# VectorE 32x32 transposes in place of TensorE transposes in a fused recommendation model

**Profiler page.** One profiled execution on the slowest core, in us unless ns is written; L12 is line 12 of the kernel. 1 busy time (PEld: TensorE's weight loads), 2 busy tenths in 40 slices (PEclk: granted clock), 3 DMA queues, 4 the chain that ended last, 5 costly groups with the idle time before them and its releaser, 6 DMA issues.

```text
span 158.3 us, 6816 instructions
## 1 busy us (share of the span) xinstructions
PE 147.1 (93%) x3084; PEld 89.3 (56%) x3084; DVE 41.2 (26%) x141; ACT 43.7 (28%) x104; POOL 101.0 (64%) x118
## 2 busy tenths in 40 slices
PE   6699976899999999999999999999999999999970
PEld 2133443556565756575666566656665666666540
DVE  3130032124232423242223213231414141414030
ACT  3030132423231324122323232323232323232103
POOL 6777777777777777777777777777777776000000
PEclk9999999999999999999999999999999999999998
DMA  4999994212222221222212121222222121000000
GB/s 84 436 399 397 394 389 124 56 50 57 63 53 55 54 56 50 59 65 55 51 54 54 57 61 56 54 54 50 59 63 55 51 54 54 17 4 6 4 0 1
DMA packets 4972, 14.85 MB, mean 94 GB/s; under 512 B 2128, under 2 KB 2128, under 8 KB 4304
## 3 DMA queue, kind: packets, MB, share of 16 engines
q0 software_dynamic: 3328, 6.82, 16.4%
q1 hardware_dynamic: 1328, 6.94, 11.6%
q10 hardware_dynamic: 288, 0.66, 1.1%
HBM read 14.41 MB, written 0.00 MB: 91 GB/s over the span
## 4 chain that ended last, share of the span: by engine, by line
PE 88%; DMA 4%; ACT 3%; issue 2%; DVE 1%; SPq 0%; ACTq 0%; DVEq 0%
PE l L373 37%; PE l L456 13%; PE em L357 8%; PE zb L417 8%; PE l L394 5%; PE rr L446 4%; DMA bot_a<-in_bot_first 4%; PE rr L437 3%; PE l L427 3%; PE ht L467 2%; ACT zs L258 2%; PE zb L387 1%; PE em L380 1%; PE zb L400 1%; ACT L274 1%
## 5 line engine op out<-in xcount | busy, mean ns | idle before, releaser
L216 POOL DMA_INDIRECT rows<-in_emb,idx_all x104 | 98.5, 947 | 31.9 <-issue 31.4
L373 PE MATMUL l<-w,h_t 128*32 128x256 f32 x1024 | 71.2, 383 | 0.1
L373 PEld LDWEIGHTS l<-w,h_t 128*32 128x32 f32 x1024 | 30.3, 109 | 13.2 <-issue 2.7
L456 PE MATMUL l<-w0z,r 126*32 126x256 f32 (+1 forms) x384 | 23.7, 379 | 0.4 <-DVE r L344 0.4
L327 DVE COPY vecs<-em 128x256 f32<-128x256 f32 x16 | 6.8, 427 | 47.9 <-PE em L357 47.9
L268 ACT ACTIVATE h<-l 128x256 f32<-128x256 f32 x16 | 6.1, 384 | 41.0 <-PE l L456 41.0
L357 PE MATMUL em<-ident,rows 128*128 128x128 f32 x104 | 17.4, 281 | 0.0
L258 ACT ACTIVATE zs<-zb 128x208 f32<-128x208 f32 x16 | 8.9, 557 | 29.2 <-PE zb L417 29.2
L456 PEld LDWEIGHTS l<-w0z,r 126*32 126x32 f32 (+1 forms) x384 | 11.1, 109 | 10.0 <-DVE r L344 3.9
L417 PEld LDWEIGHTS zb<-vecs 128*32 128x32 f32 x1024 | 13.3, 109 | 4.9 <-issue 1.3
L357 PEld LDWEIGHTS em<-ident,rows 128*128 128x128 f32 x104 | 11.7, 141 | 7.2 <-issue 7.2
(11 more groups left out here) (54 smaller groups left out, 83.2 us busy)
## 6 DMA issues: line engine op xcount, KB each, us to landing
w<-in_top_w_t SPq DMA_DIRECT2D x4, 1024.0 KB, 16.5
rows<-in_emb,idx_all POOLq DMA_INDIRECT x104, 4.6
w0z<-in_top_w0z_t SPq DMA_DIRECT2D x1, 1536.0 KB, 10.3
bot_c<-in_bot_rest ACTq DMA_DIRECT2D x1, 640.0 KB, 5.8
w0x<-in_top_w0x_t SPq DMA_DIRECT2D x1, 512.0 KB, 6.4
bot_a<-in_bot_first SPq DMA_DIRECT2D x1, 320.0 KB, 5.6
rest<-in_top_rest SPq DMA_DIRECT2D x1, 256.5 KB, 20.3
idx_raw<-in_idx SPq DMA_DIRECT2D x1, 52.0 KB, 1.9
```

The source lines that it names most:

```text
L216: nc.gpsimd.indirect_dma_start(rows[:, c, :], None, emb, bass.IndirectOffsetOnAxis(idx_all[:, c:c + 1], 0))\
L373: last = nc.tensor.matmul(l1[m % 2][n * Q:(n + 1) * Q, 0:NJ], h0_t[m % 2][:, i, j, :], w1[:, c, n * NJ:(n + 1) * NJ], start=(at == 0), sto ...
L456: last = nc.tensor.matmul(l0[j * Q:(j + 1) * Q, 0:NJ], r[0:k, c, :, :], w0z[0:k, c, j * NJ:(j + 1) * NJ], start=False, stop=(c == FC - 1))
```

**Old kernel.**

- median of 3 runs: 160.07 us (159.12 to 163.39)
- the profiled execution, its device time: 160.21 us
- its span in the profile: 158.3 us
- busy: TensorE, weight loads: 147.1, 89.3 us
- busy: VectorE, ScalarE, GpSimd: 41.2, 43.7, 101.0 us
- moved by DMA: 14.85 MB

**Reference program.**

```python
x = relu(dense_x @ bot_w0.T + bot_b0); x = relu(x @ bot_w1.T + bot_b1); x = relu(x @ bot_w2.T + bot_b2)
ly = vmap(lambda W, idx: W[idx])(emb_W, lS_i)               # 26 tables of 12500 x 128
T = concatenate([x[:, None, :], transpose(ly, (1, 0, 2))], axis=1)   # 512 x 27 x 128
Z = einsum('bid,bjd->bij', T, T)
R = concatenate([x, Z[:, _LI, _LJ]], axis=1)                # 128 + 351 = 479
z = relu(R @ top_w0.T + top_b0); z = relu(z @ top_w1.T + top_b1)
p = sigmoid(z @ top_w2.T + top_b2)
```

**Change tried.**

- VectorE gets two transposes a block, each on independent 32x32 squares. The first replaces the feat copies, rb and the copy to r: it reads the four ra groups of the bank rr (128x128) and writes r, 128 partitions, with four (c) sets of 32 columns of which three are used. The second replaces ht and ScalarE's copy: it reads h0 (128x256, SBUF) and writes h0_t (SBUF). The rows of w0z and w1 are reordered on the host to fit, and RA_GROUPS becomes a list of ten places so that each 32-partition group has at most 32 columns.
- The part of rr that no matmul writes is set to 1.0 once, which also gives the bias row (ONE).
- Layer 1 of block m-1 is placed wholly in block m: chunks 0 to 2 ahead of z, 3 and 4 after the x part, 5 after ra, 6 and 7 after the pair part. The two em groups of a block follow each other.
- `dot(m - 1)` now stands behind the second transpose in VectorE's program.
- ScalarE's first dummy activation is a Sigmoid, and another stands after the loop.

The diff, cut: semaphore declarations, the two helpers ra_out and feat_of, and the host's dictionary are left out.

```diff
 FC = 3
-FK = NF // FC
-COUNT = [FC * k + FC - 1 for k in range(FK)]
-RA_GROUPS = ((8, 1), (7, 2), (6, 3), (5, 4, 0))
-WIDTH = [sum(COUNT[k] for k in ks) for ks in RA_GROUPS]
-FIRST = [sum(WIDTH[:a]) for a in range(S)]
-KZ = sum(WIDTH)
-INSIDE = {k: sum(COUNT[n] for n in ks[:i]) for ks in RA_GROUPS for i, k in enumerate(ks)}
+RA_GROUPS = (((8, 0, 26), (1, 0, 5), (0, 0, 1)), ((7, 0, 23), (2, 0, 8), (0, 1, 2)), ((6, 0, 20), (3, 0, 11)), ((5, 0, 17), (4, 0, 14)))
+PLACES = [(a, sum(e - b for _, b, e in runs[:n]), *runs[n]) for n in range(3) for a, runs in enumerate(RA_GROUPS) if n < len(runs)]
+ONE = P - 1
 M = FC * GB
...
-KCS = [(i, j) for i in range(NI) for j in range(S)]
-AFTER_Z, AFTER_RA, AFTER_RB, AFTER_L0 = 1, 3, 4, 5
+HELD = (0, 3, 5, 6, 8)
...
-        feat = sb("feat", [M, S, KZ])
-        r = sb("r", [KZ + 1, FC, S, GB])
+        r = sb("r", [P, S, S, GB])
         h0 = sb("h0", [P, NJ])
-        h0_t = [sb(f"h0_t{i}", [P, NI, S, Q]) for i in range(2)]
+        h0_t = [sb(f"h0_t{i}", [P, HC, Q]) for i in range(2)]
...
         rr = bank("rr")
-        ra, rb = rr[:, 0:S * max(WIDTH)], rr[:, S * max(WIDTH):S * max(WIDTH) + S * M]
         l0 = bank("l0")
-        ht = bank("ht")
+        spare = bank("spare")
         l1 = [bank(f"l1{i}") for i in range(2)]
...
-            def high(m):
-                act.wait_ge(ht_mm, m + 1)
-                if m > 1:
-                    act.wait_ge(l1_mm, m - 1)
-                nc.scalar.activation(h0_t[m % 2].rearrange("p i j u -> p (i j u)"), ht[:, 0:NI * P], ACT.Copy)\
-                    .then_inc(ht_act, 1)
...
-            nc.scalar.activation(first_act[:, :], warm[:, 0:1], ACT.Relu)
+            nc.scalar.activation(first_act[:, :], warm[:, 0:1], ACT.Sigmoid)
...
-                act.wait_ge(ra_mm, m + 1)
-                if m > 0:
-                    act.wait_ge(rb_mm, m)
-                nc.scalar.activation(feat_of(0), ra_out(0), ACT.Copy)
-                nc.scalar.activation(feat_of(1), ra_out(1), ACT.Copy).then_inc(ra_act, 1)
                 act.wait_ge(l0_mm, m + 1)
                 if m > 0:
-                    act.wait_ge(ht_mm, m)
+                    act.wait_ge(h0_dve, m)
                 nc.scalar.activation(h0[:, :], l0[:, 0:NJ], ACT.Relu).then_inc(h0_act, 1)
                 if m < BLOCKS - 1:
                     embeddings(m + 1)
-                high(m)
+            nc.scalar.activation(first_act[:, :], warm[:, 0:1], ACT.Sigmoid)
             act.wait_ge(rest_in, 16)
             act.wait_ge(lt_mm, 1)
...
-            nc.vector.memset(zs[:, 0, :], 0.0)
-            nc.vector.memset(r[:, :, :, :], 1.0).then_inc(cleared, 1)
+            nc.vector.memset(zs[:, 0, :], 0.0).then_inc(cleared, 1)
...
+            dve.wait_ge(bot_dve, 1)
+            nc.vector.memset(rr[:, 0:P], 1.0).then_inc(rr_set, 1)
...
                 last.then_inc(em_dve, 1)
-                if m > 1:
-                    dot(m - 2)
                 dve.wait_ge(ra_mm, m + 1)
                 if m > 0:
-                    dve.wait_ge(rb_mm, m)
-                nc.vector.tensor_copy(feat_of(2), ra_out(2))
-                nc.vector.tensor_copy(feat_of(3), ra_out(3)).then_inc(ra_dve, 1)
-                dve.wait_ge(rb_mm, m + 1)
+                    dve.wait_ge(l0_mm, m)
+                nc.vector.transpose(r.rearrange("p c s g -> p s c g"), rr[:, 0:P].rearrange("p (s c g) -> p s c g", s=S, g=GB))\
+                    .then_inc(r_dve, 1)
+                dve.wait_ge(h0_act, m + 1)
+                if m > 1:
+                    dve.wait_ge(l1_mm, m - 1)
+                nc.vector.transpose(h0_t[m % 2].rearrange("p k u -> p (k u)"), h0[:, :]).then_inc(h0_dve, 1)
                 if m > 0:
-                    dve.wait_ge(l0_mm, m)
-                nc.vector.tensor_copy(r[0:KZ, :, :, :], rb[0:KZ, 0:S * M].rearrange("p (s c g) -> p c s g", s=S, c=FC))\
-                    .then_inc(r_dve, 1)
-            dot(BLOCKS - 2)
+                    dot(m - 1)
             dot(BLOCKS - 1)
...
-                    i, j = KCS[at]
-                    c = j * NI + i
                     if at == 0:
-                        pe.wait_ge(ht_act, m + 1)
+                        pe.wait_ge(h0_dve, m + 1)
                         if m > 1:
                             pe.wait_ge(l1_read, m - 1)
                     if m == 0:
-                        pe.wait_ge(w1_in[c * W1_DMAS // HC], 16)
+                        pe.wait_ge(w1_in[at * W1_DMAS // HC], 16)
                     for n in range(S):
-                        last = nc.tensor.matmul(l1[m % 2][n * Q:(n + 1) * Q, 0:NJ], h0_t[m % 2][:, i, j, :],
-                                                w1[:, c, n * NJ:(n + 1) * NJ], start=(at == 0), stop=(at == HC - 1))
+                        last = nc.tensor.matmul(l1[m % 2][n * Q:(n + 1) * Q, 0:NJ], h0_t[m % 2][:, at, :],
+                                                w1[:, at, n * NJ:(n + 1) * NJ], start=(at == 0), stop=(at == HC - 1))
...
-            embeddings(0, 1)
             for m in range(BLOCKS):
-                layer1(m - 2, AFTER_L0, HC)
+                embeddings(m, 1)
+                layer1(m - 1, HELD[0], HELD[1])
                 pe.wait_ge(em_act, m + 1)
                 pe.wait_ge(em_dve, m + 1)
...
-                layer1(m - 1, 0, AFTER_Z)
...
+                layer1(m - 1, HELD[1], HELD[2])
 
                 pe.wait_ge(z_act, m + 1)
-                if m > 0:
+                if m == 0:
+                    pe.wait_ge(rr_set, 1)
+                else:
                     pe.wait_ge(r_dve, m)
-                for t in range(max(map(len, RA_GROUPS))):
-                    for a, ks in enumerate(RA_GROUPS):
-                        if t < len(ks):
-                            k = ks[t]
-                            last = nc.tensor.matmul(ra_out(a)[:, :, INSIDE[k]:INSIDE[k] + COUNT[k]],
-                                                    zs[:, FC * k:FC * (k + 1), :], ident_s[:, :, 0:COUNT[k]],
-                                                    start=True, stop=True)
+                for a, at, k, first, end in PLACES:
+                    out_a = rr[a * Q:a * Q + M, 0:P].rearrange("p (s w) -> p s w", s=S)
+                    last = nc.tensor.matmul(out_a[:, :, at:at + end - first], zs[:, FC * k:FC * (k + 1), :],
+                                            ident_s[:, :, first:end], start=True, stop=True)
                 last.then_inc(ra_mm, 1)
-                layer1(m - 1, AFTER_Z, AFTER_RA)
-
-                pe.wait_ge(ra_act, m + 1)
-                pe.wait_ge(ra_dve, m + 1)
-                for s in range(S):
-                    last = nc.tensor.transpose(rb[0:KZ, s * M:(s + 1) * M], feat[:, s, :], ident[0:M, 0:M])
-                last.then_inc(rb_mm, 1)
-                layer1(m - 1, AFTER_RA, AFTER_RB)
+                layer1(m - 1, HELD[2], HELD[3])
 
                 if m == 0:
                     pe.wait_ge(w0z_in, 16)
                 pe.wait_ge(r_dve, m + 1)
                 for c in range(FC):
-                    k = KZ + 1 if c == 0 else KZ
                     for j in range(S):
-                        last = nc.tensor.matmul(l0[j * Q:(j + 1) * Q, 0:NJ], r[0:k, c, :, :],
-                                                w0z[0:k, c, j * NJ:(j + 1) * NJ], start=False, stop=(c == FC - 1))
+                        last = nc.tensor.matmul(l0[j * Q:(j + 1) * Q, 0:NJ], r[:, c, :, :],
+                                                w0z[:, c, j * NJ:(j + 1) * NJ], start=False, stop=(c == FC - 1))
                 last.then_inc(l0_mm, 1)
-                layer1(m - 1, AFTER_RB, AFTER_L0)
+                layer1(m - 1, HELD[3], HELD[4])
                 if m < BLOCKS - 1:
                     embeddings(m + 1, 0)
-
-                pe.wait_ge(h0_act, m + 1)
-                if m > 0:
-                    pe.wait_ge(ht_act, m)
-                for i in range(NI):
-                    last = nc.tensor.transpose(ht[:, i * P:(i + 1) * P], h0[:, i * P:(i + 1) * P], ident[:, :])
-                last.then_inc(ht_mm, 1)
-                if m < BLOCKS - 1:
-                    embeddings(m + 1, 1)
-
-            layer1(BLOCKS - 2, AFTER_L0, HC)
+                    layer1(m, 0, HELD[0])
+
             layer1(BLOCKS - 1, 0, HC)
...
     w0z = np.zeros((P, FC, H), w0.dtype)
-    for a, ks in enumerate(RA_GROUPS):
-        for k in ks:
-            for c in range(FC):
-                f, row = FC * k + c, FIRST[a] + INSIDE[k]
-                at = D + f * (f - 1) // 2
-                w0z[row:row + f, c, :] = w0[:, at:at + f].T
-    w0z[KZ, 0, :] = get("L0_rec_top_b0")
+    for a, at, k, first, end in PLACES:
+        for c in range(FC):
+            f, row = FC * k + c, a * Q + at
+            n = min(f, end) - first
+            if n > 0:
+                col = D + f * (f - 1) // 2 + first
+                w0z[row:row + n, c, :] = w0[:, col:col + n].T
+    w0z[ONE, 0, :] = get("L0_rec_top_b0")
```

(15 more changed lines are left out.)

**Effect.** Run time went down by 3.7%.

The changed kernel takes 153.13 us (median of 10 runs, 152.49 to 154.07), the kernel before 160.07: ratio 0.963, 95% interval 0.959 to 0.967. The forecast was 152.1. The ratio leaves out executions more than 1.5% above the fastest of their kernel, of which only the kernel before had some, so it is nearer to 1 than 153.13/160.07. In the profiled execution (152.92 us) the span is 150.7, where 150.3 was forecast.

A forecast was written before the change was run, and what follows sets the result against it. TensorE looked like the limit before; after the change GpSimd's gathers bound it: 136.3 for block 15's second group + 10.5 + 3.5 = span 150.3, plus 1.9 outside = 152.2, less 0.14 to the median: 152.1 us, range 150.8 to 155.5.

The forecast's parts named there:

- GpSimd's stream becomes the limit, 136.3 for block 15's second group: Late blocks: TensorE waits for gathers; the last gather's rows, landing at 136.2, let block 15's second group start at 136.3.
- From there 10.5 and 3.5: After block 15's second group: 10.5 us to the end of the last matmul, then 3.5 to the span's end.
- 1.9 us outside the span: Execution time outside the profiled span: 1.9 us, taken from the kernel before (160.21 against 158.3).
- TensorE's own pace 7.3, the first wait for rows near block 6: TensorE's stream: 8.07 us a block falls to 7.25, say 7.3; the slack to the gathers is gone near block 6.
- About 11 us taken from TensorE and over 6 given back: Whole loop: 0.8 x 14 = 11 us taken from TensorE, over 6 returned as waits for gathers.
- rival A: TensorE's own pace, not the gathers, sets the end: 145.6 us; chance 0.03.
- The r transpose is hidden up to 0.45: Ahead of layer 0: a 0.4 us wait for VectorE's r transpose, covered by one layer 1 chunk up to 0.45.
- ScalarE was not the limit, its copies go for nothing: ScalarE, 28% busy: its ht copy and two feat copies go, with no saving counted since it was not the limit.
- A wait costs no clock: TensorE standing still for 0.8 of 8.1 us a block leaves the granted clock at 1.00.
- Rival C: The SBUF-to-SBUF h0 transpose holds up GpSimd's descriptor writing: 159 at worst, 155.6 at half; chance 0.06.
- The table: Kernel's end: a dummy Sigmoid after the loop loads ScalarE's table during the last layer 1, saving 1.28 us.
- Its signs of being wrong: TensorE idle before layer 0 or z, gathers over 0.95, table load after last matmul, first gather wait much later than block 8.

The follow-up runs named there:

- e9: Changed kernel with 20 extra iotas on GpSimd ahead of the gathers, first gather 3.18 us later: 156.30 us.
- e11: Changed kernel with two TensorE transposes of h0 put back as extra work in every block but the last, into an unread bank: 152.98 us.
- e5: Changed kernel with the table part undone (first dummy a Relu again, Sigmoid behind the loop gone): 154.27 us.
- e7: Changed kernel with more layer 1 chunks moved ahead of the wait for the second em group in late blocks: 153.34 us.
- e12: Changed kernel with index computation split, one layer 1 chunk moved ahead of the wait from block 9 on, h1 in PSUM: 151.83 us.
- e3: Changed kernel with seven extra iotas on GpSimd ahead of the gathers, first gather 0.9 us later: 154.23 us.
- e1: Changed kernel with 52 gathers in place of 104, blocks 8 to 15 reusing the rows of blocks 0 to 7: 145.66 us.
- e2: Kernel before the change with 52 gathers, blocks 8 to 15 reusing the rows of blocks 0 to 7: 157.75 us, ratio 0.986.
- e6: Changed kernel with h0 transposed by TensorE and copied by ScalarE again, r staying with VectorE: 159.30 us.
- e8: Changed kernel with the index computation split, first 13 columns done first so that gathers start sooner: 152.94 us.

**Why the prediction was right, and where it was off.**

- *GpSimd's stream becomes the limit, 136.3 for block 15's second group.* Right, at 136.69: in e9 about all of a 3.2 us delay reaches the end, in e11 TensorE's extra work is free. 0.3 of the 0.4 missing is the gather stream itself, which ended 0.3 later through ten long gathers. That the rest is only 0.1 is partly luck: the last rows took 3.35 us to arrive, near the 3.2 that was assumed, and between 2.6 (e5, e7, e12) and 4.1 (e3, e9) in other runs.
- *From there 10.5 and 3.5.* 10.6 and 3.4.
- *1.9 us outside the span.* 2.2, in every execution of after. With the 0.4 of span this makes 0.7 of the 1.0 us by which the median missed; the rest is that executions differ.
- *TensorE's own pace 7.3, the first wait for rows near block 6.* The step that missed: 7.54, so that the removed work was priced too high. Of the 8.07 it takes off 0.82, and 0.53 came. TensorE's busy time a block fell from 8.04 (blocks 2 to 13 of before) to 7.40 (blocks 2 to 9 of after), 0.64, close to what the transposes less the added ra matmul come to (0.67); the 0.15 for fewer switches didn't show, and some 0.1 of new idle time came, most of it ahead of layer 0. That e1's gather-free blocks take 7.2 doesn't bear the sum out: those of the kernel before take 7.8 (e2), so there too the change is worth 0.6, and the base of 8.07 already held what gathers cost. As both paces may be in step with the gathers (last section), the split into terms is rough. The miss cost the forecast little, as 7.54 is still under the 7.8 that it named as the threshold. The first wait (past block 1) came at block 10; in e1 and e12, whose block 2 begins 1.9 and 2.0 us sooner than after's 34.49, it came at block 6.
- *About 11 us taken from TensorE and over 6 given back.* TensorE's busy time fell by 10.4. e1 prices at 7.5 us what half the gathers cost; only part of it is waiting for rows, the rest the slower blocks beside them. That e1's 145.66 meets rival A's 145.6 is luck: its block 1 begins at 25.0, where A has that block's second group at 27.5, and its blocks take 7.4 us on average, not 7.3.
- *The r transpose is hidden up to 0.45.* Nearly: at 0.317 the layer 0 matmuls still wait, by 0.15 us in block 7 (7.52 less 7.37), because VectorE starts 0.19 to 0.24 after the ra matmuls in blocks 2 to 9 and not 0.03. In the gather-free blocks of e1 it starts 0.10 after them, and the wait is gone.
- *ScalarE was not the limit, its copies go for nothing.* Right for the old order, in which three chunks covered the copy of h0_t; e6 shows that in the new one it would cost 0.5 a block. By busy time it is idle for 80%; by its place in the queue it is not.
- *A wait costs no clock.* True of the late blocks and wrong at block 1. TensorE stood for 1.9 us before block 1's second group, and the granted clock fell after it:

```profile
24.00:26.00 2.00, 0.32 (x2) 0.23 (x2) 0.13 (x1) 0.46 (x1) 1.53 (x2) 0.95 0.37 103
26.00:28.00 2.00, 2.00 (x22) 0.84 (x24) 0.43 (x1) 0.00 (x0) 1.39 (x3) 0.50 0.19 45
28.00:30.00 2.00, 1.93 (x80) 1.35 (x76) 0.00 (x0) 0.00 (x0) 1.70 (x2) 0.70 0.36 76
```

  0.50 is the lower level, 1.2 GHz. Block 1 took 11.35 us, where e1 has 7.62. In e5 the same wait was 1.85 us, and the clock fell too; in e6 and e11 it was 1.5, and the clock stayed at 1.00. The end didn't move: the runs of after at a mean clock of 0.989 and those at 1.00 both lie at 152.5 to 154.1. A limit outside TensorE absorbs it.
- *Rival C.* The h0 transposes held up no gather. In after none starts within one; in e5, e9, e11 and e12 seven start 0.00 to 0.22 us into one and take 0.94 to 0.95. The dot's second operation did, for 0.3 us more in all than in the kernel before, which had such rows too: its gather at 46.63, 1.04 long, started 0.2 into that operation. The prediction looked at the median length and passed over them. The Trainium skill, "SBUF — State Buffer", section on the two separate sides, names a VectorE operation with two SBUF inputs as a holder of the port pair shared with GpSimd, against a GpSimd operation that reads SBUF, and says that the other is blocked until it ends. The gather reads its indices from SBUF, and the long gathers and their absence in e12 agree with that in kind; in size they are less than the rest of the operation, 0.18 us longer where 0.30 were left (128.13).
- *The table.* 1.28 forecast, 1.1 measured in e5. The size was right and the path was not: the prediction let the dummy behind the loop load the table during the last layer 1, but it is the first dummy's load, at 1.67, that serves Relu and Copy too and the Sigmoid at the end.
- *Its signs of being wrong.* Three of them show, each in small size: a wait ahead of layer 0, gathers over 0.95, and a first wait for gathers later than block 8; and TensorE is busy for 91% of the span and not under 90%. Only the long gathers reached the time, by 0.3 us, because their stream decides it.

**What to carry to other kernels.**

Before costing work that leaves the bound engine, find the next stream that runs at a fixed pace (here 104 gathers at 1.25 us), and compute when its last item arrives and how much work stands behind it: that gave the start of the last group to 0.4 us, with some luck in how long the last rows took to arrive. Work that is then free in TensorE's time can still be dear in another engine's queue order, so undoing a step doesn't cost what its instructions take. Filling the new waits with work from behind them pays only up to the wait's length, as the moved work was covering something else.

**Not expected.**

- Gathers in flight slow TensorE by 0.25 to 0.3 us in most blocks of both kernels, without a wait for them (e1, e2).
- From block 2 to block 9 a block of after takes 7.54 us, which is six gathers (6 x 1.252 = 7.51), though nothing waits for them there; the long gathers come at the same phase, every sixth, at 42.90, 50.46, 57.97 and so on. In the gather-free blocks it is 7.2. e11 points the same way: with 0.22 us of extra work in each, its blocks 3 to 7 take 7.55. So does the kernel before: from 67.42 to 132.42 two of its blocks take 16.25 us, which is thirteen gathers (16.28). A block that would run quicker than its gathers seems to be slowed into step with them; but e8 and e12 have blocks of 7.15 beside gathers, and what does it is open.
- The rows of the last gather arrived 2.6 to 4.1 us after its start in these runs. When TensorE waits for them, as in after, e3, e8 and e9, the difference reaches the end; what sets it is open.
- Executions of after lie within 1.6 us, those of before within 5.4 (157.97 to 163.39): the start of block 0 on TensorE varied from 15.8 to 20.1 us between profiled executions of these kernels, and what the gathers bound doesn't see it.
